# Three batches of routing in place of two, and another order of the drain, in a vision tower with a scan and routed experts

**Trace summary.** One profiled execution on the slowest core, in us unless ns is written; L12 is line 12 of the kernel. 1 busy time (PEld: TensorE's weight loads), 2 busy tenths in 40 slices (PEclk: granted clock), 3 DMA queues, 4 the chain that ended last, 5 costly groups with the idle time before them and its releaser, 6 DMA issues.

```text
span 652.3 us, 7067 instructions
## 1 busy us (share of the span) xinstructions
PE 539.6 (83%) x1951; PEld 301.8 (46%) x1951; DVE 385.6 (59%) x786; ACT 252.4 (39%) x490; POOL 157.4 (24%) x145
## 2 busy tenths in 40 slices
PE   6899989999999999999938994439869009999991
PEld 2443334444344444444413441328657008888880
DVE  1124888898788888889897985487563003222220
ACT  0134443554444445355422455044344003444440
POOL 0000000000000000000006887005416763455543
PEclk9999999999999999999987996559979658999996
DMA  8969999999999999999995875475436316776740
GB/s 338 382 187 261 294 327 267 292 343 292 272 316 328 248 321 323 272 288 339 297 281 172 228 222 141 136 173 151 137 91 186 86 60 180 201 208 197 203 122 0
DMA packets 47270, 149.41 MB, mean 229 GB/s; under 512 B 7072, under 2 KB 20051, under 8 KB 45184
## 3 DMA queue, kind: packets, MB, share of 16 engines
q1 hardware_dynamic: 41648, 138.37, 70.8%
q0 software_dynamic: 4512, 8.87, 4.0%
q10 hardware_dynamic: 1072, 1.73, 0.8%
HBM read 138.56 MB, written 11.10 MB: 229 GB/s over the span
## 4 chain that ended last, share of the span: by engine, by line
PE 44%; DMA 22%; POOL 14%; issue 8%; DVE 5%; DVEq 2%; SPq 2%; ACT 2%; ACTq 1%; POOLq 0%
PE ps L386 18%; DMA ring<-x_main 14%; POOL expert_scratch L1135 11%; PE ps_up L510 8%; PE ps L522 8%; DMA bc_scratch<-bcs 4%; DVEq L755 2%; DMA par<-late 2%; POOL tokens_out L1143 2%; PE ps L451 1%; PE ps L463 1%; PE ps L394 1%; PE ps_up L430 1%; DVE dB L864 1%; PE ps L450 1%
## 5 line engine op out<-in xcount | busy, mean ns | idle before, releaser
L386 PE MATMUL ps<-ring,wt 128*128 128x512 f32 x576 | 272.7, 610 | 11.0 <-DMA ring<-x_main 10.9
L1135 POOL DMA_INDIRECT expert_scratch<-hrow,slot x65 | 76.9, 1183 | 378.9 <-DVE block_of L1035 344.3
L386 PEld LDWEIGHTS ps<-ring,wt 128*128 128x128 f32 x576 | 104.0, 192 | 138.2 <-issue 119.0
L1143 POOL DMA_INDIRECT tokens_out<-ys,ring x76 | 80.3, 1056 | 107.2 <-DVE ys L1061 89.2
L510 PE MATMUL ps_up<-ring 128*128 128x256 f32 x304 | 78.3, 404 | 10.3 <-ACT ring L691 10.3
L522 PE MATMUL ps<-ring 128*128 128x256 f32 x304 | 72.9, 383 | 0.3 <-ACT wt L698 0.3
L864 DVE TENSOR_TENSOR_SCAN dB<-dA,dB 128x2080 f32<-128x2080 f32 x16 | 71.9, 4492 | 1.5
L1061 DVE SCALAR_TENSOR_TENSOR ys<-ps,ring 128x128 f32<-128x128 f32 x76 | 23.0, 345 | 78.7 <-PE ps L533 78.4
L651 ACT ACTIVATE dA<-delta,acol 128x256 f32<-128x256 f32 x128 | 52.8, 495 | 39.1 <-DVE delta L876 29.0
L510 PEld LDWEIGHTS ps_up<-ring 128*128 128x128 f32 x304 | 59.0, 205 | 17.9 <-issue 10.5
L522 PEld LDWEIGHTS ps<-ring 128*128 128x128 f32 x304 | 58.9, 194 | 9.0 <-issue 0.6
(11 more groups left out here) (169 smaller groups left out, 489.2 us busy)
## 6 DMA issues: line engine op xcount, KB each, us to landing
ring<-x_main SPq DMA_DIRECT2D x96, 768.0 KB, 12.6
bcr<-bc_scratch SPq DMA_DIRECT2D x32, 1040.0 KB, 11.2
ring<-w SPq DMA_DIRECT2D x76, 256.0 KB, 3.0
ring<-expert_scratch SPq DMA_DIRECT2D x38, 138.0 KB, 2.7
ring_rem<-x_rem SPq DMA_DIRECT2D x16, 96.0 KB, 15.1
tokens_out<-ys,ring POOLq DMA_INDIRECT x76, 3.0
wt<-w_main ACTq DMA_DIRECT2D x6, 192.0 KB, 9.7
expert_scratch<-hrow,slot POOLq DMA_INDIRECT x65, 5.4
```

Of the source, the lines that this page charges most:

```text
L386: m = pe.matmul(psT[c % 2][:, :], wt[:, t, :], ring[:, t // SK, (t % SK) * CW:(t % SK + 1) * CW], start=(t == 0), stop=False)
L1135: nc.gpsimd.indirect_dma_start(out=xsd, out_offset=bass.IndirectOffsetOnAxis(ap=slot[:, t:t + 1], axis=0), in_=hrow[:, t, :], in_offset=No ...
L1143: nc.gpsimd.indirect_dma_start(out=out.rearrange("b l d -> (b l) d"), out_offset=bass.IndirectOffsetOnAxis(ap=x[:, O_TK:O_TK + 1].bitcast( ...
```

**Starting point.**

| what | value |
|---|---|
| median of 3 runs | 655.9 us |
| profiled execution, its own time | 654.57 us |
| its span in the trace | 652.3 us |
| TensorE matmuls busy | 539.6 us (83%) |
| DVE busy | 385.6 us (59%) |
| ACT busy | 252.4 us (39%) |
| GpSimd busy | 157.4 us (24%) |
| mean granted TensorE clock | 0.92 of full speed |

**Task.**

```python
h = tok(x)                                     # (128, 65, 128): patches @ W + b, class token, * pos_embed
h = h + scan_layer(layernorm(h))               # in_proj, conv, silu, softplus, scan over 65 tokens, out_proj
# experts, called with layernorm(h):
probs = softmax(x @ w_gating)                  # 6 experts
idx1, gate1 = argmax(probs), max(probs)
gate2 = max(probs * (1 - one_hot(idx1)))
gate1 = gate1 / (gate1 + gate2 + 1e-9)
xn = layernorm(x) * gamma
out = gate1 * (gelu(xn @ w1[idx1]) @ w2[idx1]) # the capacity never drops a token here
h = h + out
```

**Patch.** The 65 tiles are routed in three batches: 32, 20 and 13 tiles, which give 11, 10 and 17 blocks. The first batch is routed in pieces over periods 11 to 13 (mask and prefix sums, then ranks, gates and slots, then the list of blocks); a semaphore of its own lets the scatters start once the slots are there, before the list. The second batch is routed early in the drain and the third late in it, between expert steps. GpSimd scatters batches 0 and 1 before its first store. The counts of earlier tiles are summed on TensorE from prefix sums, and the gates take fewer operations. `dA` has two buffers, so that ACT's exponentials of a group wait for the scan of two groups before. The ring of loaded blocks has 14 places in place of 10, the normalised rows four in place of two, and DVE normalises six blocks ahead. Some of the expert buffers move from the patch ring to the memory of the patch weights. The diff, cut ("..." marks what is left out):

```diff
-BATCH = [(0, 40), (40, NT)]
+BATCH = [(0, 32), (32, 52), (52, NT)]
+LAST = len(BATCH) - 1
 
 XR = 256
 RB = (B * L + XR - 1) // XR + 1
 DUMMY = E * RB
 
-NXA = (BATCH[0][1] * 128 - E * (XR - 1) + XR - 1) // XR
-NXT = (B * L + E * (XR - 1)) // XR
-NXB = [NXA, NXT - NXA]
-BASE = [0, NXA]
+SURE = [(t1 * 128 - E * (XR - 1) + XR - 1) // XR for t0, t1 in BATCH[:LAST]] + [(B * L + E * (XR - 1)) // XR]
+BASE = [0] + SURE[:LAST]
+NXB = [n - b for n, b in zip(SURE, BASE)]
+NXT = SURE[LAST]
 NX = max(NXB)
-NU, NW, NY = 10, 3, 6
+NU, NW, NY, NN = 14, 3, 6, 4
...
-        dA = sb("dA", [128, NS * FW])
+        dA = sb("dA", [128, 2, NS * FW])
...
+            def batch_there(b):
+                sp.wait_ge(s_route, b + 1)
+                if b == LAST:
+                    for e in range(E):
+                        row = sp.value_load(tail_of[0:1, e:e + 1], min_val=0, max_val=E * RB * XR - XR)
+                        sp.dma_start(xsd[ds(row, XR), :].rearrange("(t p) d -> p t d", t=2), pad[:, :, :]).then_inc(s_pad, 16)
+                    sp.wait_ge(s_pad, 16 * (E + 1))
+                sp.wait_ge(s_scat[b], 16 * (BATCH[b][1] - BATCH[b][0]))
...
-                    sp.wait_ge(s_route, 1)
-                    sp.wait_ge(s_scat[0], 16 * BATCH[0][1])
+                    batch_there(0)
                     for a in range(NW):
                         load_rows(a)
                         load_weights(a)
-
-            for a in range(NW, NXA + 2):
-                if a < NXA:
-                    load_rows(a)
-                if a - 2 >= NW:
-                    load_weights(a - 2)
-            sp.wait_ge(s_route, 2)
-            for e in range(E):
-                row = sp.value_load(tail_of[0:1, e:e + 1], min_val=0, max_val=E * RB * XR - XR)
-                sp.dma_start(xsd[ds(row, XR), :].rearrange("(t p) d -> p t d", t=2), pad[:, :, :]).then_inc(s_pad, 16)
-            sp.wait_ge(s_scat[1], 16 * (BATCH[1][1] - BATCH[1][0]))
-            sp.wait_ge(s_pad, 16 * (E + 1))
-            load_rows(NXA)
-            load_rows(NXA + 1)
-            for a in range(NXA, NXT):
-                if a + 2 < NXT:
-                    load_rows(a + 2)
+                    for a in range(NW, NXB[0]):
+                        load_rows(a)
+
+            for a in range(NW, NXT):
+                if a + 1 in BASE:
+                    batch_there(BASE.index(a + 1))
+                if NXB[0] <= a + 1 < NXT:
+                    load_rows(a + 1)
                 load_weights(a)
...
-                w = (BATCH[b][1] - BATCH[b][0]) * E
+
+                nt = BATCH[b][1] - BATCH[b][0]
+                w = nt * E
                 pe.wait_ge(s_mask, b + 1)
-                pe.wait_ge(s_hrow, 2 * rows_done)
-                pe.matmul(psO[:, 0:w], tri, rt[:, 0, 0:w], start=True, stop=True)
-                pe.matmul(psO[:, 256:256 + w], ones_sq, rt[:, 0, 0:w], start=True, stop=True).then_inc(s_rank, 1)
+                pe.wait_ge(s_hrow, 2 * rows_done + (b == LAST))
+                pe.matmul(psO[:, 0:w], tri, rt[:, 0, 0:w], start=True, stop=False)
+                pe.matmul(psO[:, 0:w], ones_sq, pf[:, :, 0:nt].rearrange("p e t -> p t e"), start=False, stop=True)
+                pe.matmul(psO[:, 256:256 + E], ones_sq, pf[:, :, nt], start=True, stop=True).then_inc(s_rank, 1)
...
+            rows(G - 3)
             project(G - 1)
             expert_step(0)
-            rows(G - 3)
-            for a in range(1, 4):
+            ranks(1, G - 2)
+            for a in range(1, 6):
                 expert_step(a)
             out_proj(G - 2)
-            expert_step(4)
+            expert_step(6)
             rows(G - 2)
-            expert_step(5)
-            expert_step(6)
+            for a in range(7, 10):
+                expert_step(a)
             out_proj(G - 1)
-            expert_step(7)
+            expert_step(10)
             rows(G - 1)
             class_out()
-            expert_step(8)
+            expert_step(11)
             class_row()
-            expert_step(9)
-            pe.wait_ge(s_hrow, 2 * G + 1)
-            ranks(1, G)
-            for a in range(10, NXT + 3):
+            for a in range(12, 14):
+                expert_step(a)
+            ranks(2, G)
+            for a in range(14, NXT + 3):
...
             def decay(k):
                 act.wait_ge(s_delta, k + 1)
-                if k >= 1:
-                    act.wait_ge(s_scan, k)
-                else:
+                if k >= 2:
+                    act.wait_ge(s_scan, k - 1)
+                if k == 0:
                     act.wait_ge(s_acol, 1)
...
             rstd(G - 1)
+            route_rstd(1, G - 3)
             class_columns(G - 3)
             silu_tables()
             silu(G - 1)
             log_exp_tables()
+            copy_rows(G - 3)
             bc_and_z(G - 1)
-            expert_step(0)
-            copy_rows(G - 3)
+            route_exp(1)
             decay(G - 1)
             gelu_tables()
-            for a in range(1, 4):
+            for a in range(0, 6):
                 expert_step(a)
             class_columns(G - 2)
...
+            def route_ranks(b):
+                t0, t1, nt, v3, over_e = batch(b)
+                dr()
+                dve.wait_ge(s_rank, b + 1)
+
+                nc.vector.tensor_tensor(cnt[:, b + 1, :], psO[:, 256:256 + E], cnt[:, b, :], ALU.add)
+                nc.vector.tensor_tensor(v3(3), psO[:, 0:nt * E].rearrange("p (t e) -> p t e", e=E),
+                                        e_row(first[:, b, :], E, nt), ALU.add).then_inc(s_rank_out, 1)
...
+            def route_slots(b):
...
+                nc.vector.tensor_copy(slot[:, t0:t1], gt[:, 7, 0:nt]).then_inc(s_slots, 1)
+
+            def route_list(b):
...
-                if a >= 2:
-                    dve.wait_ge(s_xp, a - 1)
+                if a >= NN:
+                    dve.wait_ge(s_xp, a - NN + 1)
...
+            AHEAD = 6
+
             def expert_step(a):
-                gated(a - 4)
-                norm_rows(a + 1)
+                gated(a)
+                norm_rows(a + AHEAD)
 
             for c in range(G):
                 if live(c - 1):
                     evacuate(c - 1)
+                if c == ROUTE_AT + 1:
+                    route_ranks(0)
                 if live(c - 3):
                     outputs(c - 3)
+                if c == ROUTE_AT:
+                    route_mask(0)
+                if c == ROUTE_AT + 1:
+                    route_gate(0)
+                if c == ROUTE_AT + 2:
+                    route_list(0)
                 if live(c - 1):
                     normalise(c - 1)
                     conv(c - 1)
-                if c == ROUTE_AT:
-                    route_mask(0)
                 if live(c - 3):
                     residual(c - 3)
                 if live(c - 2):
@@ -1087,44 +1113,59 @@
                     softplus(c - 1)
                 if live(c - 3):
                     stats(c - 3)
-                if c == ROUTE_AT:
-                    route_gate(0)
+                if c == ROUTE_AT + 1:
                     route_slots(0)
             evacuate(G - 1)
             outputs(G - 3)
             normalise(G - 1)
             conv(G - 1)
+            residual(G - 3)
+            inputs(G - 2)
+            route_mask(1)
+            softplus(G - 1)
             norm_rows(0)
-            residual(G - 3)
+            norm_rows(1)
+            scan(G - 2)
+            norm_rows(2)
+            route_ranks(1)
+            route_gate(1)
+            norm_rows(3)
+            route_slots(1)
+            norm_rows(4)
+            stats(G - 3)
+            times_c(G - 2)
+            norm_rows(5)
             expert_step(0)
-            inputs(G - 2)
-            softplus(G - 1)
+            state_sum(G - 2)
             expert_step(1)
-            scan(G - 2)
-            outputs(G - 2)
+            inputs(G - 1)
             expert_step(2)
-            stats(G - 3)
+            residual(G - 2)
+            route_list(1)
             expert_step(3)
-            inputs(G - 1)
-            residual(G - 2)
+            scan(G - 1)
             expert_step(4)
-            scan(G - 1)
+            times_c(G - 1)
             expert_step(5)
+            state_sum(G - 1)
             stats(G - 2)
-            outputs(G - 1)
             expert_step(6)
             residual(G - 1)
             expert_step(7)
-            stats(G - 1)
             class_residual()
             expert_step(8)
+            stats(G - 1)
             class_stats()
             expert_step(9)
-            route_mask(1)
+            route_mask(2)
             expert_step(10)
-            route_gate(1)
-            route_slots(1)
-            for a in range(11, NXT + 4):
+            route_gate(2)
+            expert_step(11)
+            route_ranks(2)
+            route_slots(2)
+            expert_step(12)
+            route_list(2)
+            for a in range(13, NXT):
...
-            pool.wait_ge(s_route, 1)
```

(170 more changed lines are left out.)

44 lines of the change are left out of this document (20 added, 24 removed).

**Forecast.** It took TensorE to be bound by missing work, not matmuls, in the changed stretch: waits of 71.5 us would become 29, a gain of 42 us, giving 614 us, 8 times in 10 between 600 and 630 us.

**Outcome.** Change in run time: -6.5%.

| | before | after |
|---|---|---|
| median of 4 runs | 656.11 us (654.85 to 656.38) | 613.61 us (612.52 to 614.59) |
| ratio | 1 | 0.9355 (95% interval 0.9335 to 0.9375) |
| span of the profiled execution | 652.3 us | 612.7 us |
| TensorE matmuls busy | 539.6 us (83%) | 543.9 us (89%) |
| last `hb` of the tower starts on DVE | 391.5 us | 381.5 us |

The kernel is 42.5 us faster. TensorE does no less work than before; it waits less. These are its waits in the changed kernel from 230 to 545 us (us in total, times, longest us), the answer to the earlier trace rows. The stretch begins earlier here because the first batch is now routed earlier; the kernel before waits only 0.8 us between 230 and 320 us.

A forecast was written before the change was run, and what follows sets the result against it.

The forecast's parts named there:

- TensorE bound by missing work, not by matmuls: In the changed stretch, expert blocks wait for DVE's slots, GpSimd's tile-by-tile scatters and the loading back of rows: 71 us together.
- The sum of TensorE's waits: Waits in the tower, before the first experts and between batches, plus a new one: 71.5 us become 29, gaining 42.
- The tower's 13.1 us wait for DVE: TensorE's wait at one spot where DVE is busy routing the first batch; claimed to fall to 5 us.
- The 24 us before the first experts: 10.3 us before the first GELU and 13.3 of the 47.5 us waiting for normalised rows; claimed to fall to 10.
- The 34.2 us between the batches: TensorE's longest single wait for normalised rows, between the two batches; claimed to fall to 8 us.
- Routing in pieces: First batch's routing on DVE: three pieces fit better into DVE's idle tenths; the 13.1 us wait falls to 5.
- The edge of the middle batch: New wait of about 6 us: block 11's rows precede the last state sum on DVE; first stores queue behind 20 scatters.
- The last landing: Rows of the last batch, 13 tiles, claimed to land around 525 us.
- The price of the scatters: GpSimd in the drain: middle batch of 20 tiles about 32 us, last 13 with their two stores about 22 us.
- The check by the last blocks: After the last landing: 17 blocks from 527 us at 3.85 us each, claimed to end at 593 us.
- The tail: What follows TensorE's last work at the kernel's end; claimed to add some 20 us.
- The way to a slower kernel: DVE's middle-batch wait delays the last state sum, third routing comes after 540 us, scatters bare: about 662 us; slower 0.04.

**Why the prediction was right, and which of its steps missed.**

The prediction was 614 us, in a range of 600 to 630; 613.6 us were measured. The mechanism was right: TensorE lacked work, and a middle batch gives it some while the last rows are on their way. That the total came within a microsecond is partly luck, as the misses below cancel.

**The main cause is that less work stands behind the last routing, and here the middle batch brings that.** The first scatter of the last batch comes no earlier than before (493.9 us, and 492.1 before). But it is 13 tiles and not 25, whose rows land 23.3 us later and not 42.9, and 17 of the 38 blocks wait for them and not 23, so that the end follows 95.4 us behind the landing and not 117.3. A block takes 3.89 us. With the middle batch taken out of the changed kernel (32 tiles early, 33 late, and DVE's order of the drain fitted to it) the kernel took 646.0 us and not 613.6: its last rows landed 10.6 us earlier, at 506.6 us, but 27 blocks stood behind them, and TensorE idled 49.7 us in one piece. By the ratios to the kernel before, measured in the same series of runs, the middle batch is worth 33.6 of some 42 us against that split. Two batches of 40 and 25 tiles in the new order of the drain were not run; by an estimate from the traces they could come near three batches, so how much of the gain needs a third batch stays open.

**TensorE bound by missing work, not by matmuls: right.** Its busy time rose from 539.6 to 543.9 us while the kernel's time fell by 42.5 us.

**The sum of TensorE's waits, put at 71.5 us before (its terms add up to 71.3) and 29 after: right in total, off in its terms.** The tower's 13.1 us wait for DVE was put at 5 us, and the waits at that place add up to 4.5. The 24 us before the first experts were put at 10; the three waits there, one for normalised rows and two for ACT, are 5.1, 1.9 and 0.8 us, 7.8 together. The 34.2 us between the batches were put at 8, and 9.5 were measured. The new wait at the edge of the middle batch was put at 6, and 8.5 were measured. That is 30.3 us; the misses, between half a microsecond and two and a half, cancel. Waits outside these terms add up to 13.4 us before and 10.9 after; 3.5 of them, TensorE waiting for DVE at the routing of the last batch, are a term that the sum left out.

**Routing in pieces takes the tower's wait away: right.** With the first routing done in one piece again, but for 32 tiles, TensorE waited 10.1 us for DVE, the tower ended at 391.6 us and not at 381.5, and the kernel took 619.2 us. The smaller batch, its shorter gates and its earlier period thus took away only 3 of the 13.1 us.

**The edge of the middle batch: half of its reason was right.** The prediction named two reasons for a wait there. One was DVE's program order: the rows of block 11, the first of the middle batch, stand ahead of the last state sum. With the state sum (and the gating and the residual that follow it) put ahead of those rows, TensorE's wait fell from 8.5 to 1.5 us and the kernel took 607.9 us. The other, that the first stores queue behind 20 scatters, shows no cost in the trace: the stores do start only at 444.6 us, but DVE's waits from 381 to 530 us show none for a store, only for loaded rows (41.2 us), for TensorE (16.4 us) and for ACT (1.1 us).

**The last landing, put at about 525 us: 8 us too late.** The rows landed at 517.3 us. The price of the scatters was not the reason: the middle 20 took 32.7 us (32 were estimated), the last 13 with their two stores 21.5 (22). What was off is the start of the last batch's scatters, 493.9 us, some 8 us earlier than the forecast implied; it gave no terms for that start.

**The check by the last blocks, 593 us: near the measured 594.5 us, but by two errors against each other.** The last blocks began at 522.6 us and not at 527, and they took 71.8 us and not 65.4: 17 times 3.89 is 66.1, and left out were the block before them, which TensorE still had to multiply because DVE stood at the rows of the last batch (18 groups of first-layer matmuls follow the landing, not 17), and the lower granted clock behind the wait: the first group took 3.41 us at a clock of 0.50 of full speed (521.5 to 526.0 us), later ones 1.73 at 1.00. The tail was put at 20 us and is 18.2.

**The way to a slower kernel did not come about.** The prediction named one: DVE's wait for the middle batch could hold the last state sum, and with it the slots of the last batch, until after 540 us. Those slots were there at 493.6 us. The wait is real, though, and costs 5 us, as the kernel with the state sum put first shows.

**Two buffers of `dA`** had no term in the forecast. With one buffer the first experts waited 6.2 us longer for ACT, but the kernel took 615.2 us, within the uncertainty of the changed kernel's time: the wait at the edge of the middle batch took up more than half of it.

**What to carry to other kernels.**

When a pipeline of equal blocks waits for data that come in batches, count the blocks that stand behind the last landing and multiply by the time of one: a landing that comes 10.6 us later was worth taking here, because it left ten blocks fewer behind it. Weigh one more batch against another split of the tiles; that comparison was not run here. On engines that run in program order, look at what stands behind the first instruction that needs the next batch, and put the work that the following batch depends on ahead of it: here that was worth 5 us more. Work off the critical path is best cut to pieces that fit the idle gaps of each period; in one lump it stopped TensorE for 10 us.

**What the runs showed of the hardware.**

The pace of GpSimd's scatters depends on what DVE runs beside them. In the kernel with 33 tiles in the last batch, these scatters started 1.27 us apart (463.64 to 504.33 us in 32 steps), while no DVE operation took more than 0.4 us. During the tower, the first 32 of the changed kernel took from 310.8 to 365.8 us, about 1.7 us each, because seven of them took 1.9 to 4.2 us. Each of the seven runs beside a DVE operation of 2.3 or 4.5 us on 128x2080 operands and ends 0.8 us behind it, here in the timeline of the changed kernel:

```profile
347.37 2.33 DVE L829 TENSOR_TENSOR dB<-du,bcr 128x2080 f32<-128x2080 f32 x1
...
348.05 2.48 POOL L1176 DMA_INDIRECT expert_scratch<-hrow,slot  x1 [0.30 <-issue]
...
349.78 4.49 DVE L886 TENSOR_TENSOR_SCAN dB<-dA,dB 128x2080 f32<-128x2080 f32 x1
...
350.83 4.21 POOL L1176 DMA_INDIRECT expert_scratch<-hrow,slot  x1 [0.30 <-issue]
...
355.35 0.96 POOL L1176 DMA_INDIRECT expert_scratch<-hrow,slot  x1 [0.30 <-issue]
```

It is not the stream of patches that does it: in the drain, without patches, a scatter of 4.05 us (436.70 us) stands beside the scan of 4.49 us (435.49 us). In the six traces 63 such DVE operations end while GpSimd is at an indirect DMA, and that DMA always ends 0.76 to 0.85 us later. Why the two are tied, the traces do not show.

The 0.96 us of the short rows is not the time of the transfer: from the start of the last scatter, at 514.44 us, to the landing of its rows the chain shows 2.81 us. By the Trainium skill (Perfetto Trace Analysis, section "DMA Instruction — SWDGE (GPSIMD)") the profiler ends such an instruction when the descriptors are written, not when the data have moved; the trace agrees, 0.96 against 2.81 us.
